# Layer 1's edge stage and its last LayerNorm run as one stage

**Trace summary.** The page is one execution under the profiler, slowest core; times in us unless marked ns, Lnnn a source line. Parts: engine busy times, 40 slices in busy tenths (PEclk is TensorE's granted clock), DMA queues, the critical chain, the costliest instruction groups (busy, mean ns, idle before and its releaser), DMA issues. The chain is left out here.

```text
span 1580.5 us, 27761 instructions
## 1 busy us (share of the span) xinstructions
PE 1207.6 (76%) x7718; PEld 1040.7 (66%) x7718; DVE 1129.0 (71%) x2557; ACT 817.7 (52%) x1690; POOL 1022.5 (65%) x943
## 2 busy tenths in 40 slices
PE   3789999989799999963443333999888866888882
PEld 1789989889577777753433332776666646777772
DVE  4557856655599999986777660666556655999993
ACT  0122322222578888863877773454444420676666
POOL 5888888882345555533333334888888847999991
PEclk9999999999799999996655555999999997999997
DMA  3999999993334444329999972233333329999994
GB/s 76 155 203 245 204 202 213 206 210 104 124 123 135 140 140 137 119 73 249 331 305 307 298 230 76 68 94 82 81 82 81 81 77 186 237 275 274 274 263 130
DMA packets 273460, 272.25 MB, mean 172 GB/s; under 512 B 38103, under 2 KB 254840, under 8 KB 267090
## 3 DMA queue, kind: packets, MB, share of 16 engines
q1 hardware_dynamic: 175185, 173.79, 46.7%
q0 software_dynamic: 36000, 51.67, 11.8%
q10 hardware_dynamic: 62155, 45.31, 9.2%
HBM read 167.85 MB, written 102.40 MB: 171 GB/s over the span
## 5 line engine op out<-in xcount | busy, mean ns | idle before, releaser
L1303 ACT ACTIVATE norm_o<-norm_u,norm_nb,norm_var 125x128 f32<-125x128 f32 x800 | 317.0, 479 | 39.3 <-issue 37.8
L225 POOL DMA_INDIRECT xg<-in_x_dram,src_all x200 | 288.9, 1444 | 71.6 <-issue 71.6
L1458 POOL DMA_INDIRECT x1g<-x_after_layer,src_all x200 | 256.3, 1282 | 71.5 <-issue 70.9
L1692 POOL TENSOR_SCALAR hot<-node_iota,loc 125x125 f32<-125x125 f32 x300 | 230.6, 788 | 28.5 <-POOLq L168 20.3
L1713 PE MATMUL p_agg<-message_ring,hot 125*125 x1600 | 203.8, 282 | 50.5 <-issue 32.2
L1713 PEld LDWEIGHTS p_agg<-message_ring,hot 125*125 125x125 f32 x1600 | 186.2, 191 | 68.1 <-issue 68.1
L923 PE MATMUL p_agg<-message_ring,hot 125*125 x1600 | 195.8, 277 | 16.5 <-DVE hot L855 16.5
L1397 PE MATMUL p_r<-ident,r 128*125 128x128 f32 x400 | 94.4, 430 | 143.9 <-POOL r L1371 130.4
L923 PEld LDWEIGHTS p_agg<-message_ring,hot 125*125 125x125 f32 x1600 | 187.3, 192 | 16.8 <-issue 16.8
L1397 PEld LDWEIGHTS p_r<-ident,r 128*125 128x125 f32 x400 | 87.3, 306 | 151.1 <-issue 99.6
L1094 POOL TENSOR_TENSOR zt_rest<-zt_in,zt_rounded 128x500 fp32r<-128x500 f32 x75 | 120.4, 1606 | 85.8 <-ACT zt_rounded L1135 85.8
(11 more groups left out here) (210 smaller groups left out, 2518.7 us busy)
## 6 DMA issues: line engine op xcount, KB each, us to landing
xs<-in_x_dram SPq DMA_DIRECT2D x25, 896.0 KB
x2s<-in_x_dram SPq DMA_DIRECT2D x25, 896.0 KB
x_after_layer<-norm_o POOLq DMA_DIRECT2D x25, 896.0 KB, 9.9
x3s<-x_after_layer SPq DMA_DIRECT2D x25, 896.0 KB
out_dram<-norm_o ACTq DMA_DIRECT2D x25, 896.0 KB
z_transposed<-zt SPq DMA_DIRECT2D x75, 250.0 KB, 8.1
zt_in<-z_transposed SPq DMA_DIRECT2D x75, 250.0 KB, 2.7
z_transposed<-y ACTq DMA_DIRECT2D x75, 250.0 KB, 2.3
```

The costliest lines, as they stand in the source:

```text
L225: pool.indirect_dma_start(out=xg[k % ES][:, j, :], out_offset=None, in_=x, in_offset=bass.IndirectOffsetOnAxis(ap=src_all[:, k * TC + j:k ...
L1303: ins = act.activation(self.o[h][:, b % QD, j, :], self.u[b][:, j, :], ACT.Identity, bias=self.nb[h][:, g:g + 1], scale=self.var[h][:, g:g ...
L1458: pool.indirect_dma_start(out=xg[k % ES][:, j, :], out_offset=None, in_=x1_dram, in_offset=bass.IndirectOffsetOnAxis(ap=src_all[:, k * TC ...
L1692: ins = pool.tensor_scalar(hot[c % 4][:, g, :], node_iota[0:R, :], loc[:, t, k:k + 1], None, ALU.is_equal)
```

**Starting point.**

| | us |
|---|---|
| time, median of 3 (lowest to highest) | 1578.02 (1575.37 to 1588.29) |
| profiled execution, its own time | 1582.16 |
| profiled execution, its span | 1580.5 |
| PE, DVE, ACT, POOL busy | 1207.6, 1129.0, 817.7, 1022.5 |

**Task.**

```python
x = clip(r / R_MAX, 0, 1)
emb = exp(-0.5 * ((x[:, None] - centers) / sigma) ** 2) * NB ** 0.5 * (r <= R_MAX)[:, None]   # NB = 8
h = silu(silu(emb @ mlp_w0 + mlp_b0) @ mlp_w1 + mlp_b1)
w = (h @ mlp_w2 + mlp_b2).reshape(-1, 4, MUL)                                                # MUL = 32
ss, vv = (s @ W_up0)[senders], einsum('nmc,mk->nkc', v, W_up1)[senders]
mid_s = concatenate([w0 * ss, w3 * einsum('emc,ec->em', vv, Y1)])
mid_v = concatenate([w1 * ss * Y1, w2 * vv])
msg_s, msg_v = segment_sum(mid_s, receivers), segment_sum(mid_v, receivers)
out = concatenate([msg_s @ W_out0, einsum('nmc,mk->nkc', msg_v, W_out1)]) / 16
x = layernorm(x + out)                                                                       # eps 1e-5
```

**Modification.** The edge stage and the node stage become one. Each step does one edge chunk and two node chunks that lie some steps behind it. Messages are written by VectorE straight into the SBUF ring, so their store and reload are gone, and the ring's first message column is copied by VectorE to its end. VectorE makes all eight one-hots of a chunk in one instruction. `p_xt`, one PSUM bank, now takes the turned rows and both layers of the small network; the sums of the node chunks have two banks in place of four. The embeddings are made in the first stage, already turned, in five parts on 64 partitions; the factor of the square root of NB moves into `w_mlp0`. The slow way gets a stage of its own for its LayerNorm.

```diff
-        emb = sb("emb", [R, ET, NB])
+        emb_t = sb("emb_t", [G * NB, EPAIRS, R])
...
-                    load(ew_e[:, :, :], edge_rows(edge_weight), s_ew)
+                    for n in range(NB):
+                        load(emb_t[n::NB, :, :], edge_weight.rearrange("(i j p) -> j i p", j=G, p=R), s_ew)
...
+                    def embedding_exponents(g):
+                        part = emb_t[:, g * EMB_STEP:(g + 1) * EMB_STEP, :]
+                        ch.step(dve.tensor_scalar(far[:, :, :], part, 1.0, 1e4, ALU.is_gt, ALU.mult))
+                        ch.step(dve.tensor_scalar(part, part, 0.0, 1.0, ALU.max, ALU.min))
+                        ch.step(dve.tensor_scalar(part, part, float(NB - 1), center[:, 0:1], ALU.mult, ALU.subtract))
+                        ch.step(dve.tensor_tensor(part, part, far[:, :, :], ALU.add))
+                        dve.tensor_tensor(part, part, part, ALU.mult).then_inc(s_embx, 1)
...
+                        dve.tensor_scalar(w_mlp0[:, :, :], w_mlp0[:, :, :], float(NB) ** 0.5, None, ALU.mult)
...
+                            if a % 2 and 37 <= a < 37 + 2 * (EPAIRS // EMB_STEP):
+                                embedding_exponents((a - 37) // 2)
...
-            mo = [sb(f"mo1_{h}", [R, G, D]) for h in range(EP)]
+            ring = sb("message1_ring", [R, RING + 1, D])
+            xs = [sb(f"x3s{h}", [R, QD, TC, D]) for h in range(QS)]
+            HOTS = 3
+            hot = [sb(f"hot1_{b}", [R, G, R]) for b in range(HOTS)]
             p_xt, p_up = pb("p_xt"), pb("p_up")
             p_w = [pb(f"p_w{q}") for q in range(2)]
             p_o = [pb(f"p_o{q}") for q in range(2)]
-            p_m0, p_m1 = pb("p_m0"), pb("p_m1")
+            p_agg = [pb(f"p_agg1_{b}") for b in range(2)]
...
+            STEPS = EC + 13
+            def chunk_at(a, lag):
+                return [c for c in (2 * a - lag, 2 * a - lag + 1) if 0 <= c < NC]
...
-                    for i in range(EPAIRS):
-                        sp.wait_ge(c3, 2 * i + 2)
-                        for lo, hi in split_rows():
-                            sp.dma_start(msg[i, lo:hi, :, :], mo[i % EP][lo:hi, :, :]).then_inc(m_store[i % EP], 16)
-                    for h in range(EP):
-                        sp.wait_ge(m_store[h], 32 * uses(EPAIRS, h, EP))
+                    def program(slow):
+                        if slow:
+                            for i in range(EPAIRS):
+                                sp.wait_ge(c3, 2 * i + 2)
+                                at = i % RP * G
+                                for lo, hi in split_rows():
+                                    sp.dma_start(msg[i, lo:hi, :, :], ring[lo:hi, at:at + G, :])\
+                                        .then_inc(m_store[i % RP], 16)
+                            for h in range(RP):
+                                sp.wait_ge(m_store[h], 32 * uses(EPAIRS, h, RP))
+                            return
+                        for c in range(0, NC, QD):
+                            load_quad(sp, xs, x1_tiles, x_load, norm.u_ready, c // S, c % S)
...
-                    def turn_embedding(i):
-                        pe.wait_ge(r_in, i + 1)
-                        wait_reuse(pe, r_h1, i)
-                        pe.transpose(p_m1[:, 0:R], emb_in[i % 2][:, :], ident[0:R, 0:R]).then_inc(r_t, 1)
...
+                    def hidden0(i, k):
+                        wait_reuse(pe, r_h2, i)
+                        wait_reuse(pe, t_copied, k + 1)
                         for v in range(TC):
-                            mm = pe.matmul(p_m1[:, v * R:(v + 1) * R], w_mlp0[:, v, :], emb_t[i % 2][:, :],
+                            mm = pe.matmul(p_xt[:, v * R:(v + 1) * R], w_mlp0[:, v, :], emb_t[:, i, :],
                                            start=True, stop=True)
                         mm.then_inc(r_m0, 1)
 
-                    def hidden1(i):
+                    def hidden1(i, k):
                         pe.wait_ge(r_h1, i + 1)
-                        wait_reuse(pe, r_h2, i)
-                        pe.matmul(p_m0[:, 0:CN], w_mlp1[:, :], h1[i % 2][:, :], start=True, stop=True)\
+                        wait_reuse(pe, t_copied, k + 1)
+                        pe.matmul(p_xt[:, 0:CN], w_mlp1[:, :], h1[i % 2][:, :], start=True, stop=True)\
...
+                    def turn(k):
                         pe.wait_ge(g_done[k % ES], (k // ES + 1) * (16 * TC))
                         wait_reuse(pe, t_copied, k)
+                        done = min(k + 4, EC)
+                        pe.wait_ge(r_h1, (done + 1) // 2)
+                        pe.wait_ge(r_h2, done // 2)
                         for j in range(TC):
                             mm = pe.transpose(p_xt[:, j * R:(j + 1) * R], xg[k % ES][:, j, :], ident[0:R, 0:R])
                         mm.then_inc(t_done, 1)
+                    def path_weights(k):
...
+                    def aggregate(c):
+                        _, at = nc.values_load_multi_w_load_instructions(
+                            slots[0:1, c * TC:(c + 1) * TC], engines=(mybir.EngineType.PE,), min_val=0,
+                            max_val=RING - 1,
+                            skip_runtime_bounds_check_because="a place in the ring, made on the chip from compares")
+                        chunks = min(c // 2 + 2 + c % 2, EC)
+                        pe.wait_ge(o_ready, c + 1)
+                        pe.wait_ge(c3, chunks)
+                        pe.wait_ge(mirrored, (chunks - 1) // RC + 1)
+                        wait_reuse(pe, norm.u_ready, c - 1)
+                        for j in range(TC):
+                            for k in range(2):
+                                mm = pe.matmul(p_agg[c % 2][0:R, j * D:(j + 1) * D], hot[c % HOTS][:, 2 * j + k, :],
+                                               ring[:, k:k + RING, :][:, bass.ds(at[j], 1), :]
+                                               .rearrange("p a d -> p (a d)"), start=(k == 0), stop=(k == 1))
+                        mm.then_inc(a_done, 1)
+                    def program(slow):
+                        pe.wait_ge(wl_ready, 1)
+                        for a in range(STEPS):
+                            k = a - 4
+                            if 0 <= k < EC:
+                                turn(k)
+                            if 0 <= k - 1 < EC:
+                                outputs(k - 1)
+                            if a < EC:
+                                (hidden1 if a % 2 else hidden0)(a // 2, k)
+                            if 0 <= k < EC:
+                                path_weights(k)
+                                up(k)
+                            if not slow:
+                                for c in chunk_at(a, 15):
+                                    aggregate(c)
...
+                    def program(slow):
+                        for a in range(STEPS):
+                            k = a - 4
+                            scaled = [] if slow else chunk_at(a, 26)
+                            if 0 <= k < EC:
+                                turned(k)
+                            if a < EC:
+                                (hidden2 if a % 2 else hidden1)(a // 2)
+                            for c in scaled[:1]:
+                                norm.scale(act, c // S, c % S)
+                            if 0 <= k < EC:
+                                path_weights(k)
+                            for c in scaled[1:]:
+                                norm.scale(act, c // S, c % S)
+                                norm.store(act, c // S, c % S)
+                            if not slow:
+                                for c in chunk_at(a, 20)[1:]:
+                                    norm.root(act, c // S, c % S)
+                        if not slow:
+                            norm.stored(act)
...
-                        out_m = mo[i % EP][:, c * TC:(c + 1) * TC, :]
+                        at = k % RC * TC
+                        out_m = ring[:, at:at + TC, :]
...
-                        wait_reuse(dve, m_store[i % EP], i // EP * 32)
+                        if slow:
+                            wait_reuse(dve, m_store[k // 2 % RP], k // 2 // RP * 32)
+                        else:
+                            wait_reuse(dve, a_done, 2 * k + 5 - 2 * RC)
...
+                    def mirror(k):
+                        dve.wait_ge(c3, k + 1)
+                        dve.tensor_copy(ring[:, RING, :], ring[:, 0, :]).then_inc(mirrored, 1)
+                    def one_hot(c):
+                        wait_reuse(dve, a_done, c - HOTS + 1)
+                        shape = [R, G, R]
+                        dve.tensor_tensor(
+                            hot[c % HOTS][:, :, :], node_iota[0:R, :].unsqueeze(1).to_broadcast(shape),
+                            loc[:, c * TC:(c + 1) * TC, :].rearrange("p t k -> p (t k)").unsqueeze(2)
+                            .to_broadcast(shape), ALU.is_equal).then_inc(o_ready, 1)
+                    def total(c):
```

(106 more changed lines are left out.)

196 lines of the change are left out of this document (56 added, 140 removed).

**Predicted.** TensorE was to bound the merged stage at 10.8 us a step: 33 us edges alone, 486 us both, 27 us last chunks, about 28 us ends, 574 us against 615 us; forecast 1537 us, range 1497 to 1580 us.

**Effect.** The kernel now needs 5.8% less time.

| | before | after |
|---|---|---|
| time, median (lowest to highest), us | 1583.15 (1575.37 to 1589.44) | 1488.93 (1487.36 to 1496.48) |
| profiled execution, its span, us | 1580.5 | 1485.8 |

The kernel got faster: the ratio is 0.942, with an interval of 0.936 to 0.948, 94 us by the medians.

What follows compares the result with a forecast made beforehand.

Steps and rivals of the forecast that it cites:

- The step that failed: Merged stage: TensorE sets each step of one edge chunk and two node chunks, about 10.5 us, 10.8 us with waits.
- the second engine: VectorE in a merged step: 3.9 us of edges and 5.45 us for two node chunks, 9.3 us, below TensorE.
- The edge part: TensorE's edge work per merged step: 58.21/65 of 6.56 us, 5.87 us, less a little for the embeddings.
- The sums: TensorE's sums of two node chunks in each merged step: twice 2.04 us.
- The register loads: TensorE's register loads for the sums: 32.2 us of waiting over 100 chunks, 0.6 us more a step.
- The waits between engines: In-order waits between engines in each merged step: 0.3 us, an estimate.
- The rival that TensorE and VectorE would hold each other up at 12.2 us: Merged stage: two buffers make each wait every step; stage 637 us, kernel 1600 us; chance 0.15 for slower by over 1%.
- The ends: Around the merged steps: ten last chunks 27 us at VectorE's 2.7 us; start, last store and barriers about 28 us.
- That the messages' store and reload cost nothing: Two old stages: removing the messages' store and reload saves nothing not already in their 615 us.
- The embeddings in the first stage: First stage: some microseconds of VectorE work move there, which its gathers at 1.80 us each should hide.

**Why the prediction had the right direction and missed the size.**

**The main cause of the gain** is that two stages with different limits became one. Before, gathers on GpSimd paced the edge stage, with turned rows every 6.19 us on the mean, while VectorE was busy for 57% of it (193 of 340 us), and GpSimd and VectorE together filled the node stage at 2.33 us a chunk, after 33 us between the last turned rows and the first node sum. After, one edge chunk and two node chunks take 9.15 us, where they took 10.85 us, and the 33 us are gone: first turned rows to last node sum fell from 567 us to 473 us, which is the 94 us measured. VectorE sets the step of 9.15 us: it is busy for 237.69 of 240 us in the middle of the stage, the step stayed when work was taken from TensorE, and it fell when work was taken from VectorE.

That the step goes by the fullest engine is shown by taking the parts alone. One stage with three one-hots of eight still on GpSimd took 1534.0 us, GpSimd setting the step at 9.9 us; that is 42 us less than the 1576.1 us of the kernel before run beside it. The kernel before with only the one-hots moved to VectorE, in its two old stages, took 1611.0 us, slower than those 1576.1 us. The move costs 35 us by itself and is worth 39 us in the stretch from the first to the last turned row of the one stage (481.5 us without it, 442.2 us with it), where GpSimd has its gathers as well and VectorE, busy for 209.92 of 240 us without the move, has room. The Trainium skill's Perfetto Trace Analysis, in its Optimization Strategy for performance opportunities, says that where the most contended engine changes over time, interleaving those regimes may help; this case agrees, by those 94 us.

**The step that failed: TensorE sets the step at 10.5 us, 10.8 us with waits.** The step is 9.15 us, and VectorE sets it. With one of three products of the path weights left out, TensorE had 0.45 us less to do and two steps stayed at 18.31 us. With three of eight one-hots left out, VectorE had less to do and two steps took 17.86 us. So TensorE needs at most 8.93 us, which is also the pace of the change's first steps, and VectorE's 9.15 us is what the prediction had put at 9.3 us, as the second engine. TensorE was over-sized in all three terms, 1.6 us together:
- The edge part was put at 5.87 us, the busy share of a stage that waits for gathers, times 6.56 us. Those 6.56 us were too long, as the 71.5 us of idle time hold 10.87 us ahead of the first gather; from first to last the gathers follow each other every 6.35 us a chunk, and the same share of that is 5.69 us. In the run with fewer one-hots, 8.93 less 3.49 us for the sums leaves 5.44 us, the embeddings' turning gone.
- The sums were put at 2 x 2.04 us by their busy time; they take 3.49 us. Sixteen matmuls that stand alone show 2.01 us, but in a stream the next begins after 1.75 us. So 0.26 us of the 2.01 us lie over the work behind it where there is some, and a busy time counts them wherever a pause follows.
- The register loads were put at 0.6 us since TensorE was idle for "issue" 32.2 us before. In the new stage it is idle for 10.1 us before its sums, put down to VectorE's sums and not to "issue". What the 32.2 us were is not shown; most likely waits for GpSimd's one-hots. With all one-hots on VectorE in the two old stages TensorE was idle for 86.1 us before the sums, 71.2 us of them put down to VectorE's one-hots and none to "issue".

The sums of a chunk standing alone, from the timeline of TensorE in the kernel before (start, us, what, idle before):

```profile
1439.83 2.01 PE L1713 MATMUL p_agg<-message_ring,hot 125*125 x16 [0.70 <-issue]
1442.13 2.01 PE L1713 MATMUL p_agg<-message_ring,hot 125*125 x16 [0.29 <-issue]
```

and in the stream of the kernel after, from its chain of waits, where a piece lasts until the next work begins:

```profile
1401.85 1.76 PE p_agg L1555 x16
```

The Trainium skill's Perfetto Trace Analysis, in Identifying the Most-Contended Engine, says that the busy share of matmuls is not a good measure of how close a kernel is to roofline, since they are pipelined. The traces agree that it does not tell a full TensorE from one that is not: matmuls were busy for 239.76 us of 240 where TensorE held the step at 8.93 us, and for 239.53 us of 240 where VectorE held it at 9.15 us.

**The waits between engines,** put at 0.3 us a step, were less: VectorE is busy for 237.69 of 240 us, which leaves 0.1 us a step. The rival that TensorE and VectorE would hold each other up at 12.2 us did not come, although both are near full.

**The ends** went the other way. The prediction had 55 us for the start, the last ten chunks, the last store and the barriers. From the first gather to the first turned rows took 17 us, and from the last turned rows to the end 61 us, 78 us together. The steps were over-sized by 77 us (519 us forecast for all of them, 442 us measured), the ends under-sized by 23 us, and the net is about the 53 us by which the gain was missed (94 us in place of 41 us). Of the ends, the start and what lies behind the last node sum were put at 28 us without a row; they take 17 us and 30 us, and the trace before shows nearly the same, 17 us and 27 us.

**That the messages' store and reload cost nothing** was assumed for the two old stages, so that their removal was worth nothing in the sum. What they cost there was not measured by itself. GpSimd was busy for 60.00 of 60 us in the middle of the node stage, so they cannot have set the pace in that stretch; but in the 33 us between the stages TensorE's idle time before its first sums, 15.1 us, ends with the reload of the messages, so some of these 33 us may be theirs. In the one stage they are not free as they were put back there, beside the ring: the kernel took 1528.6 us, 40 us above the change, and first to last turned row took 31 us more, since ScalarE's issues of output stores then last up to 5.89 us (1.39 us at most in the change) and hold up the copies that TensorE waits for. So some 31 us of the gain hang on the messages staying in SBUF, as some 39 us hang on the one-hots; one stage with neither was not run, and the two need not add up.

**The embeddings in the first stage** cost nothing that stands out: the first gather of the changed stage starts at 965.1 us, and at 961.9 to 975.9 us in five runs that share its first stage, and at 969.2 us and 957.7 us in two executions with the old embeddings. With that spread a cost of some microseconds is not excluded.

**What to carry to other kernels.**

When two stages are to be run as one, add up per engine what a step needs in steady state, taken from the distance between starts in a dense stretch and not from busy time, and move work off the engine that then comes out fullest; the move may cost by itself and pay only in the merged stage. When a chain of waits names one engine and a second one is 1% from full, take a little work from each in turn: here the chain named TensorE, and VectorE set the step. Once several limits are within 4% of each other (9.15 us for VectorE, 8.93 us for TensorE and 8.86 us for a round through ScalarE here), relieving one of them alone brings little.

**What the runs showed of the hardware.**

An issue of a store holds ScalarE, which computes nothing during it, and how long it lasts differs. The longest took 1.39 us in the change, with 141 GB/s in the middle of the stage; 5.89 us with the messages' round trip put back in the one stage, at 179 GB/s; and 4.07 us in the kernel before, whose node stage moved 273 GB/s in the 60 us from 1440 us. So the mean traffic alone does not order them. In the run with the round trip the long ones are those that overlap loads issued by SyncE (2.1 to 5.9 us; the five that overlap none took 1.24 us at most). Why they take that long, these runs do not show.

The same one-hot on GpSimd (125 x 125) took 0.79 us on the mean in the node stage before, and 0.62 us among the gathers of the merged stage. The median is 0.60 us in both, so only a part of them takes longer, up to 1.74 us. VectorE was busy for 99% of the time in the one and 87% in the other (209.92 of 240 us). Which of the differences between the two stages does it was not tested. The Trainium skill's page SBUF — State Buffer, in the section SBUF: two separate sides, says that GpSimd and VectorE share a port pair that a GpSimd instruction, or one of VectorE's of certain kinds, holds for the whole instruction; no run here isolates that.
